# Other transfer order, split columns, and head 0 projected ahead of the values in an attention and expert kernel

**Trace summary.** The page is one execution under the profiler, slowest core; times in us unless marked ns, Lnnn a source line. Parts: engine busy times, 40 slices in busy tenths (PEclk is TensorE's granted clock), DMA queues, the critical chain, the costliest instruction groups (busy, mean ns, idle before and its releaser), DMA issues.

```text
span 204.1 us, 3649 instructions; the slowest of 8 cores (201.1 to 204.1 us)
## 1 busy us (share of the span) xinstructions
PE 190.6 (93%) x1189; PEld 169.3 (83%) x1189; DVE 134.3 (66%) x328; ACT 134.9 (66%) x296; POOL 133.0 (65%) x88
## 2 busy tenths in 40 slices
PE   7299889999999999999999999997997899999993
PEld 2068758889989898799999999876997899999992
DVE  2679599777875787676678779666592453443544
ACT  2571669798798899788779886636744656464230
POOL 0064627799979999996797971432595976795000
PEclk9979999999999999999999999999999999999999
DMA  5999940789603006008600000000058376520001
GB/s 149 242 316 328 314 187 4 175 254 310 140 0 103 3 0 189 22 2 200 212 3 0 2 0 3 0 0 0 3 160 196 111 222 160 163 77 0 3 0 51
DMA packets 6498, 21.96 MB, mean 108 GB/s; under 512 B 848, under 2 KB 1360, under 8 KB 6480
## 3 DMA queue, kind: packets, MB, share of 16 engines
q1 hardware_dynamic: 6480, 21.73, 37.0%
HBM read 21.46 MB, written 0.26 MB: 106 GB/s over the span
## 4 chain that ended last, share of the span: by engine, by line
PE 60%; POOL 12%; DMA 11%; ACT 6%; DVE 4%; issue 3%; SPq 3%; ACTq 0%; DVEq 0%; POOLq 0%
PE PS L428 16%; PE PS L429 14%; PE PS L430 14%; DMA raw_v<-wv 7%; PE PS L511 7%; PE PS L497 4%; POOL rot_lo L1193 4%; POOL gu_lo L1193 4%; DMA raw_d<-wd 3%; PE PS L644 2%; POOL rot_f L1220 2%; PE PS L524 2%; POOL qk_lo L1193 1%; POOL v_lo L1193 1%; ACT rot_hi L682 1%
## 5 line engine op out<-in xcount | busy, mean ns | idle before, releaser
L1193 POOL TENSOR_TENSOR gu_lo<-raw_gu,gu_hi 128x768 fp32r<-128x768 f32 x16 | 29.3, 1845 | 4.0 <-DVE h_lo L1109 2.8
L1193 POOL TENSOR_TENSOR rot_lo<-rot_f,rot_hi 128x768 fp32r<-128x768 f32 x14 | 25.8, 1844 | 9.3 <-ACT rot_hi L682 9.3
L1160 DVE SCALAR_TENSOR_TENSOR hv<-PS,w_tok,sil 128x96 f32<-128x96 f32 x64 | 15.7, 312 | 24.2 <-PE PS L430 19.5
L1220 POOL TENSOR_TENSOR rot_f<-cosx,sinx 128x768 f32<-128x768 f32 x14 | 28.1, 2010 | 3.7 <-DVE sinx L983 3.7
L979 DVE TENSOR_TENSOR cosx<-PS,rope_sb 128x768 f32<-128x768 f32 x16 | 15.3, 957 | 16.5 <-PE PS L430 16.5
L752 ACT ACTIVATE prob<-PS,negmax 128x256 f32<-128x256 f32 (+1 forms) x31 | 17.7, 574 | 11.7 <-DVE negmax L990 11.7
L1193 POOL TENSOR_TENSOR qk_lo<-raw_qk,qk_hi 128x512 fp32r<-128x512 f32 x16 | 21.5, 1346 | 3.4 <-ACT qk_hi L682 3.3
L428 PE MATMUL PS<-gu_hi,h_hi 128*128 128x384 f32 x64 | 22.0, 344 | 0.4 <-DVE h_lo L1109 0.4
L428 PE MATMUL PS<-h_hi,qk_hi 128*128 128x512 f32 (+1 forms) x64 | 21.9, 342 | 0.5 <-DVE sinx L983 0.2
L430 PE MATMUL PS<-gu_hi,h_lo 128*128 128x384 f32 x64 | 21.7, 338 | 0.0
L429 PE MATMUL PS<-gu_lo,h_hi 128*128 128x384 f32 x64 | 21.6, 338 | 0.0
(11 more groups left out here) (133 smaller groups left out, 554.3 us busy)
## 6 DMA issues: line engine op xcount, KB each, us to landing
raw_gu<-wgu SPq DMA_DIRECT2D x8, 768.0 KB, 7.2
raw_qk<-wqk SPq DMA_DIRECT2D x8, 512.0 KB, 5.1
raw_d<-wd SPq DMA_DIRECT2D x8, 384.0 KB, 6.7
raw_v<-wv SPq DMA_DIRECT2D x4, 512.0 KB, 10.6
raw_o<-wo SPq DMA_DIRECT2D x4, 512.0 KB, 11.2
wcols_sb<-wcols SPq DMA_DIRECT2D x2, 512.0 KB, 9.9
rope_sb<-rope SPq DMA_DIRECT2D x1, 768.0 KB, 13.7
xn<-x SPq DMA_DIRECT2D x2, 256.0 KB, 4.1
```

Source lines behind the costliest of these rows:

```text
L1160: last = nc.vector.scalar_tensor_tensor(hv[:, s % HV, cols], up[:, cols], w_tok[:, t, g * GE + e:g * GE + e + 1], sil[:, s % SIL, cols], A ...
L1193: return nc.gpsimd.tensor_tensor(dst, src, hi.bitcast(F32), ALU.subtract)
L1220: nc.gpsimd.tensor_tensor(rot_f[:, :], cosx[:, :], sinx[:, :], ALU.add).then_inc(rotated, 1)
```

**Starting point.**

- median of 3 runs: 206.8 us (206.04 to 206.86)
- span of the profiled execution, slowest core: 204.1 us (cores 201.1 to 204.1)
- mean granted clock of TensorE, by core: 0.981 to 0.997
- TensorE busy: 190.6 us, 93%
- VectorE, ScalarE, GpSimd busy: 134.3, 134.9, 133.0 us
- moved by DMA: 21.96 MB
- longest link of the chain up to 45 us: the values' second transfer, 33.9%

**Task.**

```python
# x (4, 512, 256), c (4, 256); M = 256, H = 16 heads of D = 128, 32 experts, top 8
mod = (silu(c) @ wmod).reshape(4, 6, 1, 256)
sa, ca, ga, sb, cb, gb = (mod[:, n] for n in range(6))
ga, gb = (sign(g) * maximum(abs(g), 0.25) for g in (ga, gb))
h = layernorm(x) * (1 + ca) + sa
x = x + ga * attention(h)      # q, k, v per head, rope on q and k, causal softmax, output projection
h = layernorm(x) * (1 + cb) + sb
x = x + gb * experts(h)        # router softmax, top 8 of 32, silu(h wg) * (h wu) wd, weighted sum
```

**Change tried.** x and the modulation columns are stored as separate contiguous pieces. The identity is stored behind c and comes with it in one transfer. The first columns are issued by ScalarE, the second ones by SyncE behind the first output weights, and the second values move ahead of the mask. The second columns are computed one at a time in heads 6 to 9, into a buffer of their own. Head 0 is split and projected ahead of the values of group 0, and the first rot_hi stands ahead of one copy and one split on ScalarE. Left out of the diff: the uses of the identity, which only change from `id_f[:, :]` to `id_f`, the transfer's semaphore and argument, and `MOD_HEAD = 6`.

```diff
--- before.py
+++ after.py
@@ -80,7 +81,6 @@
 
 
         x_own = sb("x_own", [P, QT, M])
-        id_f = sb("id_f", [P, P])
         ones = sb("ones", [P, 1])
         epsilon = sb("epsilon", [P, 1])
         minus_half = sb("minus_half", [P, 1])
@@ -91,7 +91,8 @@
         mod = sb("mod", [P, 4 * C])
         gate = sb("gate", [P, 2, M])
         gsign = sb("gsign", [P, M])
-        c_both = sb("c_both", [P, M + C])
+        c_both = sb("c_both", [P, M + C + P])
+        id_f = c_both[:, M + C:M + C + P]
         gabs = c_both[:, 0:M]
         c_row = gabs
         y_kept = gabs
@@ -149,6 +150,7 @@
         rot_hi = ab("rot_hi", [P, 2, T + Q], F32R)
         rot_lo = ab("rot_lo", [P, 2, T + Q], F32R)
         product = [cosx[:, q * M:(q + 1) * M] for q in range(3)] + [sinx[:, 0:M]]
+        product2 = [xn[:, q, :] for q in range(2 * C)]
         negmax = ab("negmax", [P, 2, QT])
         rowsum = ab("rowsum", [P, 2, QT])
         rinv = ab("rinv", [P, 2, QT])
@@ -382,19 +383,17 @@
                 reach(sp, wlo_d, g - 1)
                 sp.dma_start(raw_d[:, g % 2], wd[g]).then_inc(ld_d[g % 2], 16)
 
-            sp.dma_start(xn[:, 0:2, :], x[:, 0:2, :]).then_inc(ld_x[0], 16)
+            sp.dma_start(xn[:, 0:2, :], x[0]).then_inc(ld_x[0], 16)
             sp.dma_start(c_both[:, :], c_rows).then_inc(ld_c, 16)
-            sp.dma_start(xn[:, 2:4, :], x[:, 2:4, :]).then_inc(ld_x[1], 16)
-            sp.dma_start(wcols_sb[:, 0], wcols[:, 0]).then_inc(ld_mod[0], 16)
-            sp.dma_start(id_f[:, :], ident).then_inc(ld_id, 16)
+            sp.dma_start(xn[:, 2:4, :], x[1]).then_inc(ld_x[1], 16)
+            load_qk(0)
             load_v(0)
-            load_qk(0)
-            sp.dma_start(wcols_sb[:, 1], wcols[:, 1]).then_inc(ld_mod[1], 16)
             sp.dma_start(rope_sb[:, :, :], rope).then_inc(ld_rope, 16)
             load_qk(1)
+            load_v(1)
             sp.dma_start(mask[:, :], maskf).then_inc(ld_mask, 16)
-            load_v(1)
             load_o(0)
+            sp.dma_start(wcols_sb[:, 1], wcols[1]).then_inc(ld_mod[1], 16)
             load_o(1)
             sp.dma_start(wrows_sb[:, :, :], wrows).then_inc(ld_gates, 16)
             sp.dma_start(x_own[:, :, :], xo).then_inc(ld_own, 16)
@@ -549,15 +548,15 @@
 
             pe.wait_ge(idle_set, 1)
             keep_warm(WARM_FIRST, BK_Y)
-            pe.wait_ge(ld_id, 16)
+            pe.wait_ge(ld_c, 16)
             turn_h(0)
             keep_warm(WARM_TURN[0], BK_Y)
             turn_h(1)
             keep_warm(WARM_TURN[1], BK_Y)
             pe.wait_ge(hlo_done[0], 1)
-            project_v(0)
             pe.wait_ge(hlo_done[1], 1)
             project_qk(0)
+            project_v(0)
             project_v(1)
             project_v(2)
             project_qk(1)
@@ -769,6 +768,7 @@
                 act.wait_ge(var_ready, n)
                 nc.scalar.activation(std, variance, ACT.Sqrt, bias=epsilon[:, :]).then_inc(std_ready, 1)
 
+            act.dma_start(wcols_sb[:, 0], wcols[0]).then_inc(ld_mod[0], 16)
             act.wait_ge(ones_set, 1)
             load_table(0, ACT.Sqrt)
             for half in range(2):
@@ -778,8 +778,7 @@
             nc.scalar.activation(c_row, c_row, ACT.Silu).then_inc(silu_c, 1)
             nc.scalar.activation(c_silu[:, :, :], c_both[:, M:M + C].unsqueeze(2).to_broadcast([P, C, P]),
                                  ACT.Silu).then_inc(silu_c, 1)
-            for c in range(C):
-                split_v(0, c)
+            split_qk(0)
 
             def shift_scale(dst, src, slot, b):
 
@@ -793,18 +792,19 @@
                 act.wait_ge(h_turned, half + 1)
                 shift_scale(h_f[:, 1, tok], PS[:, BK_H[half][1], 0:Q], 0, 1).then_inc(h_act, 1)
                 if half == 1:
-                    split_qk(0)
+                    split_v(0, 0)
                 act.wait_ge(h_act, half + 1)
                 act.wait_ge(h_dve, half + 1)
                 copy(h_hi[:, :, tok], h_f[:, :, tok]).then_inc(hhi_done, 1)
+            split_v(0, 1)
             split_qk(1)
             split_qk(2)
             v_copy(0)
-            for c in range(C):
-                split_v(1, c)
+            split_v(1, 0)
             v_copy(1)
+            rot_high(0)
             v_copy(2)
-            rot_high(0)
+            split_v(1, 1)
             v_copy(3)
             split_o(0)
             load_table(1, ACT.Exp)
@@ -932,16 +932,18 @@
                     last = nc.vector.bn_aggr(meanvar[:, j, :], stats[:, j, :])
                 last.then_inc(var_ready, 1)
 
-            def mod_columns(n):
-
-                dve.wait_ge(ld_mod[n], 16)
+            def mod_column(n, q):
+
+                o = 2 * C * n + q
+                nc.vector.tensor_tensor_reduce((product2 if n else product)[q], c_row[:, :], wcols_sb[:, n, q, :], 1.0,
+                                               float(q >= C), ALU.mult, ALU.add, mod[:, o:o + 1]).then_inc(cols_ready, 1)
+
+            def mod_columns():
+                dve.wait_ge(ld_mod[0], 16)
                 dve.wait_ge(silu_c, 1)
                 for q in range(2 * C):
-                    o = 2 * C * n + q
-                    reach(dve, cols_ready, o - 2 * C + 1)
-                    nc.vector.tensor_tensor_reduce(product[q], c_row[:, :], wcols_sb[:, n, q, :], 1.0, float(q >= C),
-                                                   ALU.mult, ALU.add, mod[:, o:o + 1]).then_inc(cols_ready, 1)
-                dve.wait_ge(cols_ready, 2 * C * (n + 1))
+                    mod_column(0, q)
+                dve.wait_ge(cols_ready, 2 * C)
 
             def shifted_tokens(half):
                 tok = slice(half * Q, (half + 1) * Q)
@@ -960,12 +962,11 @@
             for half in range(2):
                 inverse_deviation(half + 1, rstd[:, 2 * half:2 * half + 2])
                 norm(half)
-            mod_columns(0)
+            mod_columns()
             for half in range(2):
                 shifted_tokens(half)
             for half in range(2):
                 low_tokens(half)
-            mod_columns(1)
 
             def low_o(m):
                 dve.wait_ge(whi_o, m + 1)
@@ -1055,6 +1056,10 @@
                     out_low(j - 1)
                 if j < H - 3:
                     low_o(j + 1)
+                if j == MOD_HEAD:
+                    dve.wait_ge(ld_mod[1], 16)
+                if MOD_HEAD <= j < MOD_HEAD + 2 * C:
+                    mod_column(1, j - MOD_HEAD)
             add_halves(H - 1)
             low_o(H - 2)
             row_max(H - 2, 0)
@@ -1237,9 +1242,10 @@
                 nc.gpsimd.tensor_tensor(rstd2[:, t:t + 1], var_eps[:, t:t + 1], minus_half[:, :],
                                         ALU.pow).then_inc(rstd_ready, 1)
 
+            low_qk(0)
             for c in range(C):
                 low_v(0, c)
-            for m in range(3):
+            for m in range(1, 3):
                 low_qk(m)
             for c in range(C):
                 low_v(1, c)
@@ -1302,10 +1308,9 @@
     qk = np.stack([wk, wq], 0).reshape(2, C, P, H // 2, 2, D)
     cols = wmod.T.reshape(6, M, M)
     same = {
-        "wcols": cols[[SA, CA, SB_, CB]].reshape(2, 2 * C, P, M).transpose(2, 0, 1, 3),
+        "wcols": cols[[SA, CA, SB_, CB]].reshape(2, 2 * C, P, M).transpose(0, 2, 1, 3),
         "wrows": halves(wmod).reshape(P, C, 6, M)[:, :, [GA, GB]].reshape(P, C, 2 * M),
         "rwT": halves(rw.T),
-        "ident": np.eye(P, dtype=np.float32),
         "wqk": qk.transpose(3, 2, 4, 1, 0, 5),
         "wv": by_group(wv.reshape(M, H * D), H // VG),
         "wo": wo.reshape(H // VG, VG, D, M).transpose(0, 2, 1, 3),
@@ -1317,9 +1322,9 @@
         b, part = divmod(core, PARTS)
         keys, mine, rope, mask = tables(part)
         cores.append({
-            "x": x[b][keys].reshape(TB, P, M).transpose(1, 0, 2),
+            "x": x[b][keys].reshape(2, TB // 2, P, M).transpose(0, 2, 1, 3),
             "xo": x[b][mine].reshape(QT, P, M).transpose(1, 0, 2),
-            "c_rows": np.concatenate([np.broadcast_to(c[b], (P, M)), c[b].reshape(C, P).T], 1),
+            "c_rows": np.concatenate([np.broadcast_to(c[b], (P, M)), c[b].reshape(C, P).T, np.eye(P)], 1).astype(np.float32),
             "rope": rope,
             "maskf": mask,
             **same,
@@ -1328,7 +1333,7 @@
 
     import concourse.bacc as bacc
     nc = bacc.Bacc("TRN2", target_bir_lowering=False, num_devices=CORES)
-    names = ["x", "xo", "c_rows", "wcols", "wrows", "rwT", "rope", "ident", "maskf", "wqk", "wv", "wo", "wgu", "wd"]
+    names = ["x", "xo", "c_rows", "wcols", "wrows", "rwT", "rope", "maskf", "wqk", "wv", "wo", "wgu", "wd"]
     aps = [nc.dram_tensor(k, cores[0][k].shape, F32, kind="ExternalInput").ap() for k in names]
     out = nc.dram_tensor("out", (P, QT, M), F32, kind="ExternalOutput").ap()
     build(nc, *aps, out)
```

More of the change, by code:

```diff
@@ L55 @@
 LATE = H - 3
+MOD_HEAD = 6
 WARM_FIRST, WARM_TURN, WARM_NORM = 12, (2, 12), (1, 2, 0)
@@ L69, with build @@
 BK_OUT = [7, 6]
```

(11 more changed lines are left out.)

**After the run.** Change in run time: +3.0%.

Measured with the kernel before on the same chips: 206.25 us before (6 runs) and 212.2 to 212.7 us after, ratio 1.0305 (95% interval 1.0254 to 1.0355), so about 6.3 us more.

The account below looks back on a forecast made before the run. TensorE was taken to bound the kernel from head 1 on. Scores 0.7 us earlier and closing gaps made -1.1 us; weighed against contention up to 0.5 us and a clock loss of 1.65 us, this gave 206.0 us, range 204.4 to 207.4.

Parts of the forecast that it names:

- The four products, 0.42 us each, fall in VectorE's slack.: Heads 6 to 9: the second columns' four products, some 0.42 us each, were to fit in VectorE's slack.
- Contention of the first columns with x, up to 0.5 us.: At the start: the first columns' transfer contends with that of x, a loss of up to 0.5 us.
- The second h_lo done at 16.0 us.: Ahead of head 0's projection, which needs both halves of h_lo: the second half was estimated done at 16.0 us.
- The wait for the second values goes, and TensorE becomes the limit.: Ahead of head 0's scores: second values about 2.4 us earlier; TensorE's 10.2 us of projections then put scores at 26.2 us.
- The way to the slower side: Ahead of the projections: TensorE idles 3 us, then a lower clock loses 1.65 us, about 207.4 us; chance of slower 0.14.
- the gain of 1.1 us: Up to 45 us: head 0's scores 0.7 us earlier and TensorE gaps between 28 and 45 us perhaps closing, total -1.1 us.

**Why the prediction was wrong.**

The prediction was 206.0 us with a range of 204.4 to 207.4 us, a small gain; the change costs 6.3 us (ratio 1.0305). The main cause is the place of the four products of the second modulation columns. Put into heads 6 to 9 of the kernel before, with nothing else changed, they take it from 205.85 to 210.25 us: 4.4 of the 6.3 us.

- **"The four products, 0.42 us each, fall in VectorE's slack."** This step failed, and it is the main one. Each takes 2.06 us, since it stands just behind the rope, whose last operation sets off GpSimd's addition of 2.03 us: the product starts 0.25 us behind that addition and ends 0.29 us behind its end. Both of its operands lie in SBUF. With the products in heads 6 to 9 of the kernel before and one operand in PSUM, in the same place and size and 0.24 us behind the same addition, each took 0.41 us, and head 6 to head 10 took 28.98 us, against 33.45 us with both in SBUF and 28.95 us without any products there. And what stands behind the product is no slack: the row maxima of the next head are next on VectorE, then the exponentials, which waited 2.13 us for them, then the attention on TensorE. The share of VectorE's busy time (66% before) said nothing of this. The Trainium skill, "SBUF — State Buffer", section "SBUF: two separate sides", states that VectorE and GpSimd share a port pair, and that a VectorE operation with two SBUF inputs and a GpSimd operation that reads SBUF shut each other out for a whole instruction, the one that starts first going first; the trace agrees, with 2.06 against 0.41 us. The rows that warned were in the profile before, where these same four products stood at the start: the first took 1.51 us beside a GpSimd subtraction, and the others, behind it, 0.41 us each:

```profile
14.54 3.28 POOL L1193 TENSOR_TENSOR qk_lo<-raw_qk,qk_hi 128x512 fp32r<-128x512 f32 x2
...
16.60 1.51 DVE L942 CUSTOM_DVE_ANT_0 cosx<-c_both,wcols_sb 128x256 f32<-128x256 f32 x1
...
18.04 0.41 DVE L942 CUSTOM_DVE_ANT_0 cosx<-c_both,wcols_sb 128x256 f32<-128x256 f32 x1
```

- **"Contention of the first columns with x, up to 0.5 us."** The sign was right and the size off. With that transfer issued by ScalarE at once, it ran beside x, and the second half of x was used from 9.09 instead of 6.18 us on the mean of the cores. With it issued by SyncE behind x again, in the changed kernel, this came to 7.15 us, and head 0's exponentials started at 30.34 instead of 32.40 us (before 30.22). The issue on ScalarE alone, in the kernel before, cost 1.3 us (207.15 against 205.85 us). Part of the way from x to head 0 is the same collision as in the heads: with x late, GpSimd's first subtraction of weights starts 0.3 us ahead of the fourth product of the first columns, which then takes 1.48 instead of 0.42 us, on all eight cores both after and with the issue alone, and on one of eight before. What that collision costs by itself was not tried. The Trainium skill, "DMA: Bandwidth & Descriptors", section "Issuing engines are not separate DMA queues", says that transfers from different issuing engines run on the same 16 DMA engines and interleave; the trace agrees, with x 1.9 us later.
- **"The second h_lo done at 16.0 us."** It was done at 19.6 us on the slowest core, as everything ahead of it hangs on x. As head 0 needs both halves of h_lo and the first values only one, the new order also puts TensorE's first projection at 19.1 us on the mean of the cores; in the kernel before with only the issue moved, so with the values first, it was 17.3 us. Head 0's exponentials started at 32.40 us in the changed kernel and at 31.57 us in that one. So with x late the new order seems to cost 0.8 us; the order by itself was not tried.
- **"The wait for the second values goes, and TensorE becomes the limit."** This held: rot_lo was done at 28.8 us, and TensorE worked without a gap from 19.7 us to the scores at 31.0 us. The prediction gave the projections ahead of the scores 10.2 us, with 2.31 us for each head; in the profile before a head takes 2.10 us (16.94 to 19.04 us), which makes 9.7 us, and core 0 of the changed kernel took 9.7 us (20.02 to 29.75 us). But a wait that is taken away gives nothing when the start slips by more.
- **The way to the slower side** was seen in a lesser thing: TensorE idling 3 us ahead of the projections and then getting a lower clock. This came about too, on two of the eight cores: TensorE idled 2.92 us ahead of the projections on cores 5 and 6 and 1.69 to 2.65 us on the others, and between 20 and 25 us the granted clock was 0.66 on those two, with the half level of 1.2 GHz in it, and 1.00 on the other six. From the second h_lo to head 0's exponentials the two took 14.5 us and the six 13.0 us. So it costs those cores 1.5 us, close to the 1.65 us that the prediction gave it; of the mean over the cores it is 0.4 of the 2.2 us at the start, and the slowest core's span was 210.4 us on both, against 210.0 us on the slowest of the others.

The two main causes account for the loss. By single changes to the kernel before they add up to 5.7 us of the 6.3 (4.4 and 1.3). With the products taken out of the changed kernel and the first columns issued by SyncE again, the cores that kept a granted clock of 0.97 or more had a mean span of 202.3 us (20 cores), against 209.2 us in the changed kernel (34 cores) and 202.5 us in the kernel before (52 cores). So the gain of 1.1 us that the prediction added up for the rest of the change was not seen either; a gain of a few tenths can't be told from these cores.

Some 0.6 us that were won back behind the attention were not traced.

**What to carry to other kernels.**

Work moved "into slack" must be priced where it lands: look which GpSimd operation runs at that moment, whether the VectorE operation reads two tiles from SBUF, and what stands next in VectorE's list; one operand in PSUM, or a start just ahead of GpSimd's, took the wait away here. A load needed first is not made faster by a second issuing engine for the next one: here the first one landed 3.1 us later. In a profile, a group of equal operations in which one takes over three times as long as the others (1.51 and 0.41 us here) points to such a collision.

**What the runs showed that was not expected.**

- A start 0.2 us earlier or later decides 1.6 us: VectorE's subtraction to o_lo, the low part of the output weights, took 0.50 us when it started 0.17 us ahead of GpSimd's addition, and 2.11 us when it started 0.03 us behind it. In the kernel before with the products in heads 6 to 9 and their row of silu(c) in PSUM, this cost 1.38 us between heads 10 and 11 on seven of eight cores, in a stretch that the edit did not touch. The 0.73 us that this kernel lost in head 4, where the row is copied, look the same: the copy took 0.41 us, and the subtraction behind it 1.98 us instead of 0.52.
- The wait seems to go both ways: GpSimd's split of the values took 1.46 us where it started 0.3 us ahead of a delayed product's end, and 1.29 us on the mean in the kernel before.
- In the kernel before with the first columns issued by ScalarE, the second half of x is used 3.1 us later for 0.5 MB issued beside it, but the kernel ends only 1.3 us later.
